# Small groups of a causal-attention kernel: each column turned by one full transpose, or by two half-height transposes into two PSUM banks

**Profiler page.** The page is one execution under the profiler, slowest core; times in us unless marked ns, Lnnn a source line. Parts: engine busy times, 40 slices in busy tenths (PEclk is TensorE's granted clock), DMA queues, the critical chain, the costliest instruction groups (busy, mean ns, idle before and its releaser), DMA issues.

```text
span 882.3 us, 17983 instructions
## 1 busy us (share of the span) xinstructions
PE 871.1 (99%) x6379; PEld 847.5 (96%) x6379; DVE 680.1 (77%) x1707; ACT 323.8 (37%) x723; POOL 534.6 (61%) x575
## 2 busy tenths in 40 slices
PE   9997999999999999999999999999999999999998
PEld 6897899999999999999999999999999999999998
DVE  6785577787887877878778778787787787787875
ACT  5765533333333233333333333323323323333232
POOL 4858254665666656656566566666665666666644
PEclk9998999999999999999999999999999999999999
DMA  3600010222222221221221212212212122122222
GB/s 123 181 1 19 7 30 19 49 87 72 55 86 54 67 90 36 85 79 49 84 72 56 84 41 81 83 44 84 72 55 85 42 84 79 49 84 66 57 70 78
DMA packets 25628, 58.30 MB, mean 66 GB/s; under 512 B 4866, under 2 KB 14596, under 8 KB 25540
## 3 DMA queue, kind: packets, MB, share of 16 engines
q0 software_dynamic: 9312, 25.44, 10.9%
q1 hardware_dynamic: 15364, 30.66, 9.7%
q10 hardware_dynamic: 864, 1.05, 0.4%
HBM read 31.96 MB, written 25.17 MB: 65 GB/s over the span
## 4 chain that ended last, share of the span: by engine, by line
PE 98%; issue 1%; ACT 1%; DVE 0%; POOL 0%; DVEq 0%; POOLq 0%
PE psum L704 28%; PE psum L703 28%; PE psum L705 28%; PE psum L823 4%; PE psum L735 2%; PE psum L690 1%; PE psum L745 1%; PE psum L497 1%; PE psum L747 1%; PE psum L651 1%; PE psum L635 1%; PE psum L675 0%; PE psum L516 0%; PE psum L596 0%; PE psum L806 0%
## 5 line engine op out<-in xcount | busy, mean ns | idle before, releaser
L1567 POOL TENSOR_TENSOR hid_lo<-region,hid_hi 128x384 fp32r<-128x384 f32 (+1 forms) x220 | 222.1, 1010 | 234.5 <-ACT hid_hi L1075 234.0
L703 PE MATMUL psum<-xT_hi,wgu_hi 128*128 128x384 f32 (+1 forms) x880 | 294.6, 335 | 0.0
L704 PE MATMUL psum<-xT_lo,wgu_hi 128*128 128x384 f32 (+1 forms) x880 | 294.1, 334 | 0.0
L705 PE MATMUL psum<-xT_hi,wgu_lo 128*128 128x384 f32 (+1 forms) x880 | 294.0, 334 | 0.0
L1075 ACT ACTIVATE hid_hi<-region 128x384 fp32r<-128x384 f32 (+1 forms) x220 | 115.0, 523 | 391.5 <-DVE region L1392 391.5
L703 PE MATMUL psum<-wdn_hi,hid_hi 128*128 128x256 f32 x660 | 190.7, 289 | 0.0
L705 PE MATMUL psum<-wdn_hi,hid_lo 128*128 128x256 f32 x660 | 185.8, 282 | 0.0
L704 PE MATMUL psum<-wdn_lo,hid_hi 128*128 128x256 f32 x660 | 185.6, 281 | 0.0
L703 PEld LDWEIGHTS psum<-xT_hi,wgu_hi 128*128 128x128 f32 x880 | 165.7, 188 | 0.3 <-ACT ctxT L1031 0.3
L704 PEld LDWEIGHTS psum<-xT_lo,wgu_hi 128*128 128x128 f32 x880 | 165.7, 188 | 0.0
L705 PEld LDWEIGHTS psum<-xT_hi,wgu_lo 128*128 128x128 f32 x880 | 165.2, 188 | 0.0
(11 more groups left out here) (195 smaller groups left out, 1002.4 us busy)
## 6 DMA issues: line engine op xcount, KB each, us to landing
out<-region SPq DMA_DIRECT2D x20, 768.0 KB, 3.3
compact_rows<-region SPq DMA_DIRECT2D x21, 256.0 KB, 2.1
ctxT<-in_w_ffn SPq DMA_DIRECT2D x12, 320.0 KB, 3.9
compact_rows<-region SPq DMA_DIRECT2D x21, 128.0 KB, 1.7
region<-compact_rows,out_idx POOLq DMA_INDIRECT x125, 3.3
region<-biased_rows,table_idx POOLq DMA_INDIRECT x66
out<-region SPq DMA_DIRECT2D x1, 640.0 KB, 2.9
region<-in_w_qk ACTq DMA_DIRECT2D x1, 512.0 KB, 6.5
```

The source lines that it names most:

```text
L703: mm(o, lhs[0], rhs[0], start=start, stop=False)
L704: mm(o, lhs[0], rhs[1], start=False, stop=False)
L705: return mm(o, lhs[1], rhs[0], start=False, stop=stop)
L1567: G.tensor_tensor(hid_lo[:, slot, 0:n], hid[:, j % 2, 0:n], hid_hi[:, slot, 0:n].bitcast(F32), ALU.subtract).then_inc(hlo_done, 1)
```

**Timings so far.**

| | before |
|---|---|
| time, median of 3 executions | 884.04 us (882.98 to 885.63) |
| time of the profiled execution | 884.53 us |
| span of the profiled execution | 882.3 us |
| PE busy (share of the span), instructions | 871.1 us (99%), 6379 |
| DVE busy | 680.1 us (77%) |
| ACT busy | 323.8 us (37%) |
| POOL busy | 534.6 us (61%) |
| mean granted TensorE clock | 0.996 |
| share of L635 (the small transposes) in the chain that ended last, head matmuls L651, sums L675 | 1%, 1%, 0% |

**Computes.**

```python
h = tok_ref(x, tok_weights)                      # take(weights, positions(x)): at most 129 different rows
h = h + attn_ref(layernorm(h), in_proj_weight, in_proj_bias, out_proj_weight, out_proj_bias)
h = h + ffn_ref(layernorm(h), router_w, w_gate, w_up, w_down, ws_gate, ws_up, ws_down)

def attn_ref(query, ...):                        # S = B = 128, E = 256, 16 heads of 16
    scores = einsum('sbd,tbd->bst', q, k) * hd ** -0.5
    attn = softmax(scores, axis=-1)
    ctx = einsum('bst,tbd->sbd', attn, v).reshape(S, B, E)
    return einsum('sbe,fe->sbf', ctx, out_proj_weight) + out_proj_bias
```

**Change tried.** The 64-column window that each column's full-height transpose wrote (128 columns over both halves, with the columns past its own width overwritten by the next column's) is replaced. Each column of width w is turned by two transposes of w rows by 128 columns, one from partitions 0 to w - 1 into bank 6 and one from partitions 64 to 64 + w - 1 into bank 7, and only w columns are written. A small group now fits its bank whole, so its columns are one batch (before: one batch each in groups 0 to 2, two each in groups 3 to 6, 11 in all, each with both halves in one of the banks 6 and 7 by turns). ScalarE copies each bank once for a group, 14 copies in place of 11. A group's transposes wait until both copies of the group before them are out, where a batch used to wait for the batch before the last.

```diff
@@ -119,21 +119,7 @@
 assert even(NE + 1) <= HW
 
 
-def small_batches():
-
-    out = []
-    for g in range(G1):
-        b = GB * g
-        while b < GB * (g + 1):
-            e = b + 1
-            while e < GB * (g + 1) and OFFSET[e] - OFFSET[b] + HW <= 256 and OFFSET[e + 1] - OFFSET[b] <= 256:
-                e += 1
-            out.append((g, b, e))
-            b = e
-    return out
-
-
-SMALL = small_batches()
+assert all(OFFSET[GB * (g + 1)] - OFFSET[GB * g] <= 512 for g in range(G1))
 BATCHES = [x for x in batches() if x[0] >= G1]
 LOADS = 4
 HOT_AFTER = {0: (13,), 1: (14,), 2: (15,)}
@@ -625,16 +611,16 @@
 
             def small_transposes(g):
 
-                def step(n, b0, b1):
-                    pe.wait_ge(us_norm, 2 * (g + 1))
-                    pe.wait_ge(den1_sb, 2)
-                    after(pe, trs_out, n - 1)
-                    o = bank[6 + n % 2].rearrange("p (k c) -> p k c", k=K)
-                    for b in range(b0, b1):
-                        at = OFFSET[b] - OFFSET[b0]
-                        last = nc.tensor.transpose(o[:, :, at:at + HW], ctxn_small[:, g % 2, b - GB * g, :], ident)
-                    last.then_inc(trs_ps, 1)
-                return [lambda n=n, b0=b0, b1=b1: step(n, b0, b1) for n, (gg, b0, b1) in enumerate(SMALL) if gg == g]
+                pe.wait_ge(us_norm, 2 * (g + 1))
+                pe.wait_ge(den1_sb, 2)
+                after(pe, trs_out, K * g)
+                for b in range(GB * g, GB * (g + 1)):
+                    at, w = OFFSET[b] - OFFSET[GB * g], OFFSET[b + 1] - OFFSET[b]
+                    for k in range(K):
+                        rows = slice(HW * k, HW * k + w)
+                        last = nc.tensor.transpose(bank[6 + k][:, at:at + w], ctxn_small[rows, g % 2, b - GB * g, :], ident[rows, rows])
+                        if b == GB * (g + 1) - 1:
+                            last.then_inc(trs_ps, 1)
 
             for g in range(G1):
                 pe.wait_ge(cvs_pool, g + 1)
@@ -654,8 +640,7 @@
                 if g == 0:
                     last_query()
                 if g >= 1:
-                    for step in small_transposes(g - 1):
-                        step()
+                    small_transposes(g - 1)
                 if g == 1:
                     last_value()
                 if g == 2:
@@ -682,7 +667,7 @@
 
                 def step(n, b0, b1, k):
                     pe.wait_ge(unit_norm, QUADS * (g + 1 - G1))
-                    pe.wait_ge(trs_out, len(SMALL))
+                    pe.wait_ge(trs_out, K * G1)
                     after(pe, tr_out, K * n + k - 1)
                     for b in range(b0, b1):
                         o = OFFSET[b] - OFFSET[b0]
@@ -810,7 +795,7 @@
             for g in range(G1, NG):
                 pe.wait_ge(cv_act, g + 1 - G1)
                 pe.wait_ge(cv_pool, g + 1 - G1)
-                work = transposes(g - 1) if g > G1 else small_transposes(g - 1)
+                work = transposes(g - 1) if g > G1 else [lambda: small_transposes(G1 - 1)]
                 for q in range(QUADS):
                     u = QUADS * (g - G1) + q
                     after(pe, unit_norm, u - 1)
@@ -960,12 +945,10 @@
             cv_small_part(1, 2, 4).then_inc(cvs_act, 1)
 
             def small_columns_out(g):
-                for n, (gg, b0, b1) in enumerate(SMALL):
-                    if gg == g:
-                        w = OFFSET[b1] - OFFSET[b0]
-                        act.wait_ge(trs_ps, n + 1)
-                        A(ctxT[:, :, OFFSET[b0]:OFFSET[b1]], bank[6 + n % 2].rearrange("p (k c) -> p k c", k=K)[:, :, 0:w],
-                          ACT.Copy).then_inc(trs_out, 1)
+                at, w = OFFSET[GB * g], OFFSET[GB * (g + 1)] - OFFSET[GB * g]
+                act.wait_ge(trs_ps, K * (g + 1))
+                for k in range(K):
+                    A(ctxT[:, k, at:at + w], bank[6 + k][:, 0:w], ACT.Copy).then_inc(trs_out, 1)
 
             def cv_part(g, lo, hi):
                 if g == G1 + 1:
@@ -1049,7 +1032,7 @@
                 if g == NG - 4:
                     A(warm, ident[:, 0:1], ACT.Silu)
                 if g == EARLY + 2:
-                    act.wait_ge(trs_out, len(SMALL))
+                    act.wait_ge(trs_out, K * G1)
                     ctx_high(0)
 
             def x_high(c, par, t):
@@ -1200,7 +1183,7 @@
             for g in range(G1):
                 dve.wait_ge(rs_ready, g + 1)
                 dve.wait_ge(us_ps, 4 * (g + 1))
-                after(dve, trs_ps, sum(gg <= g - 2 for gg, _, _ in SMALL))
+                after(dve, trs_ps, K * max(0, g - 1))
                 for r in range(2):
                     V.tensor_tensor(
                         ctxn_small[:, g % 2, :, HW * r:HW * (r + 1)].rearrange("p b (h d) -> p h b d", h=4),
@@ -1309,7 +1292,7 @@
                     u = QUADS * (g - G1) + q
                     dve.wait_ge(unit_ps, u + 1)
                     if q == 0 and g == G1 + 1:
-                        dve.wait_ge(trs_ps, len(SMALL))
+                        dve.wait_ge(trs_ps, K * G1)
                     if q == 0 and g >= G1 + 2:
                         for k in range(K):
                             dve.wait_ge(tr_ps[k], sum(gg <= g - 2 for gg, _, _ in BATCHES))
```

**Predicted.** TensorE was taken to bound nearly all from 48 us on, and to be in the chain up to 37 us. Small-group savings of 2.0, less 0.2 to 0.4, plus 0.3 were put at -1.8 us: 882.3 us, range 880.8 to 885.0.

**After the run.** Change in run time: +0.71%.

| | before | after |
|---|---|---|
| time, median of 6 executions each | 883.86 us (882.98 to 885.63) | 889.79 us (888.69 to 893.13) |
| span of the profiled execution | 882.3 us | 886.5 us |
| PE busy, instructions | 871.1 us, 6379 | 874.2 us, 6435 |
| mean granted TensorE clock of the profiled execution | 0.996 | 0.988 |

The ratio is 1.0071, with a 95% interval from 1.0059 to 1.0084: the change makes the kernel 5.9 us slower. The mean granted clock of the six executions after is 0.983 to 0.988.

What follows compares the result with a forecast made beforehand.

Steps and rivals of the forecast that it cites:

- behind the small groups the change touches nothing: From 48 us to the end the waits are nearly all TensorE and untouched, so time saved in small groups should reach the end.
- Two half-height transposes do overlap: In the small groups, whether a column's two half-height transposes overlap decides the sign; a pair was taken at 80 ns.
- I forecast 0.64 us: A small group's transposes fall from 1.02 to about 0.64 us, 2.7 us over seven groups as an upper bound.
- The rival that I gave: Small groups: half-height pairs don't overlap, 1.28 in place of 1.02 us; about +2 us, 886 us; no chance of its own.
- Its 80 ns: Time per half-height transpose without overlap, beside full-height transposes of about 60 columns at 81 ns each.
- the gain at a full clock: Net saving from the small groups' shorter transposes, about 1.8 us or 0.2% of the time.
- 2.0 less 0.2 to 0.4 plus 0.3: Five groups up to ScalarE's stretch give 2.0 us; group 4's first copy returns 0.2 to 0.4; group 6 adds perhaps 0.3.
- The saving of group 5: Group 5's gain in transposes falls behind ScalarE's work at 37.8 to 41.5 us and is lost.

**Why the prediction was wrong.**

Forecast was 882.3 us, 1.8 us off the time; measured was 889.8 us, 5.9 us on it, outside the range of 880.8 to 885.0 us.

**The main cause** is TensorE's granted clock, which the narrow transposes bring down. In the profiled execution after, it falls to half (1.2 in place of 2.4 GHz) at 36.3 us, after five groups of narrow transposes, and stays there to 53.3 us; before, it is full there. The 32 sum matmuls take 7.07 us in place of 3.76 us, and from the sums' start to the first transposes of the wide groups the kernel takes 15.85 us in place of 9.91 us. With every half-height transpose made 64 rows by 64 columns, and number, order, banks, waits and copies left alone, the sums took 3.76 us again and the kernel 883.5 us, against 884.3 us for the kernel before beside it.

**The step that failed** is the one that took durations at a full clock for granted: that behind the small groups the change touches nothing, so that time taken off them reaches the end. The change touches it through the clock. The narrow transposes replace eight instructions of 128 rows by 128 columns, 1.02 us a group, by sixteen of 2 to 57 rows and columns, 0.6 to 0.7 us a group. The profile records TensorE as busy for all of 32 to 36 us in both kernels, so the busy share doesn't show the difference. With the one new wait (0.45 us at 28.0 us) taken away, TensorE was recorded as busy from 24 to 40 us without a break, and the clock still fell and the kernel took 890.7 us. The Trainium skill, "TensorE: Matmul & The Clock Gate", section "What's actually happening", says that a monitor sets the clock by how busy the engine has been; this case's traces agree only if busy means something other than the profile's busy time. The same page, section "Part 4: PE-mode transpose", says that transposes do not count as busy in the same way as other matmuls; the traces here show that their form counts too, as 128x128 transposes held the clock there and 64x64 ones did in seven of ten executions, where narrow ones without dummy work never did.

**The other reasons were put to the test.** Issuing the transposes so that neighbours don't overlap made the clock fall too, and the kernel took 897.8 us. The old kernel with three of eight columns left out of each group, which shortens its transposes to 0.6 to 0.7 us, kept the clock in its profile and took 881.8 us. So neither the overlap nor the shorter time nor the earlier arrival is the cause, and a fall as early as 36 us was seen only with narrow transposes.

**The steps that held.** Two half-height transposes do overlap: sixteen take 0.60 us in group 0, and 0.86 us when issued one half after the other, all at a full clock. I forecast 0.64 us. The Trainium skill, "TensorE: Matmul & The Clock Gate", section "Part 3: Packing small matmuls — row/col tiling", says that a weight load overlaps a matmul in flight only where their row groups differ; the 0.26 us between the two orders agrees. The rival that I gave (no overlap, 1.28 us a group, 886 us) fell, as even without neighbours in other rows sixteen take 0.86 us, 54 ns each. Its 80 ns came from a row whose form is 58 rows by 58 columns, not the full height that I named, and the small groups' first columns are far narrower.

**A term that was mis-sized** is the gain at a full clock, forecast as 1.8 us (its own terms, 2.0 less 0.2 to 0.4 plus 0.3, add up to 1.9 to 2.1 us). Measured it is about 1.0 us. In the profile of the 64x64 form the sums begin 15.29 us behind the first small transposes in place of 16.29 us. In the seven of its ten executions that kept the clock the median is 882.8 us, 1.5 us under the kernel before. With TensorE's wait ahead of the sums filled by dummy matmuls, and the clock kept in ten of ten executions, it is 883.3 us, 1.0 us under it (ratio 0.9986, 0.9976 to 0.9995). Part of what the transposes save went into the new wait for VectorE at 28 us, 0.36 us with the 64x64 form: VectorE was working without a break there. The saving of group 5 was lost behind ScalarE's copies and scalings, as forecast. It came back as a longer wait ahead of the sums, 1.29 us in place of 0.77 us, and that may have a price of its own: three of ten executions with 64x64 transposes ran at a mean clock of 0.990 and took 886.2 to 889.0 us, and none of ten did when the wait was filled. That is a pointer and no proof, as the profiled execution kept the clock through the wait of 1.29 us.

**What stays open** is whether few rows or few columns bring the clock down, as the 64x64 form changed both, and whether plain matmuls of the same narrow form would do it as well, as none were put in the transposes' place. Open too is why dummy matmuls ahead of the narrow transposes kept the clock in only four of ten executions. With 64x64 transposes and dummy matmuls ahead of them in one kernel, five of ten lost it, and the one profiled lost it at 43.9 us, 1.1 us behind the end of a wait of 1.09 us; where the other kernels' occasional losses began wasn't seen.

**What to carry to other kernels.**

Replacing a few large TensorE instructions by many narrow ones can lower the clock for everything behind them, though the recorded busy time stays full. Look at the granted clock in windows behind the change, at the time of an unchanged line (the sums' 3.76 us), and at the mean clock of every execution, before looking at waits. Where narrow pieces cost the same time as wide ones (0.60 against 0.64 us a group here), leave them wide, and where a speed-up only lengthens a wait, dummy work inside that wait can be free (the sums began at 40.26 us with it and at 40.30 us without).

**What the runs showed of the hardware.**

- The clock fell to half while the profile recorded TensorE as busy without a break: in the changed kernel with its new wait taken away, 8.00 of 8.00 us from 24 to 32 us and again from 32 to 40 us, and half speed from 33.8 us on.
- Once lost in this stretch, it stayed at half for 10 to 31 us: 36.3 to 53.3 us in the changed kernel, 43.9 to 54.2 us in a kernel with 64x64 transposes and dummy matmuls, 34.5 to 65.2 us with the pairs taken apart. All of these ran on through stretches where TensorE was fully recorded as busy. Behind the 5.3 us wait at 77 to 88 us it was back sooner, 3.0 us after the first matmul in the changed kernel and 6.2 us in the one before.
- Executions of one kernel fall into separate groups by it: with the 64x64 transposes 882.3 to 884.0 us at a mean clock of 0.996 to 0.998, and 886.2 to 889.0 us at 0.990. A median of few executions of such a kernel says little.
- Leaving out work of the old form made the kernel faster (881.8 us), putting it into a leaner form made it slower (889.8 us).
